# First attention: GpSimd's four transfers of routed rows set apart and one step later, VectorE's routing work a slot later

## The edit

GpSimd no longer sends the rows of batch s-3 in one block; it sends those of batch s-4, one transfer at a time, between the remainders, the reciprocal deviation and the rotation, and the rotation now stands ahead of the routing's reciprocal deviation. On VectorE the pieces of "choose" and "number" and the residual stand later among the maxima, and the statistics one unit after the residual. TensorE's prefix product moves from slot 6 to 8 and the output product from slot 10 to 11. The last batch's rows are sent after the loop.

```diff
     def pool_scatter(self, pool, chain, b, w, by_act=False):
+        self.pool_numbers(pool, chain, b, w, by_act)
+        for k in range(TPB * TOPK):
+            self.pool_put(pool, w, k)
+
+    def pool_numbers(self, pool, chain, b, w, by_act=False):
         if self.clean and is_first(b):
             pool.wait_ge(self.keep.s_slots_clean, 16 * (E + 1))
         wait(pool, self.norm.s_out if by_act else self.norm.s_second, b + 1)
         wait(pool, self.s_rows, b + 1)
         chain(self.nc.gpsimd.tensor_tensor(self.rows[:, w, :], self.rows0[:, w, :], self.keep.no_rows[:, :], ALU.add))
-        for k in range(TPB * TOPK):
-            pool.indirect_dma_start(
-                self.slots, bass.IndirectOffsetOnAxis(ap=self.rows[:, w, k:k + 1].bitcast(U32), axis=0),
-                self.norm.out[:, w, k // TOPK, k % TOPK, :], None).then_inc(self.s_scat[w], 16)
+
+    def pool_put(self, pool, w, k):
+        pool.indirect_dma_start(
+            self.slots, bass.IndirectOffsetOnAxis(ap=self.rows[:, w, k:k + 1].bitcast(U32), axis=0),
+            self.norm.out[:, w, k // TOPK, k % TOPK, :], None).then_inc(self.s_scat[w], 16)
...
             def causal_step(s, u):          # GpSimd
                 v = 1 - u
+                def put(k):
+                    if has(s - 4):
+                        route.pool_put(pool, u, k)
                 if has(s + 1):
                     left_of_a(s + 1, v)
+                if has(s - 4):
+                    route.pool_numbers(pool, chain, s - 4, u)
+                put(0)
                 if has(s + 1):
                     left_of_b(s + 1, v)
+                put(1)
                 if has(s + 3):
                     norm.pool_rstd(pool, s + 3, v)
-                if has(s - 3):
-                    route.pool_scatter(pool, chain, s - 3, v)
+                put(2)
+                if has(s + 2):
+                    rotate(s + 2, u)
+                put(3)
                 if has(s - 2):
                     route.norm.pool_rstd(pool, s - 2, u)
-                if has(s + 2):
-                    rotate(s + 2, u)
                 chain.restart()
...
-            if not causal:
-                route.pool_scatter(pool, chain, BATCHES - 1, 1, True)
+            route.pool_scatter(pool, chain, BATCHES - 1, 1, not causal)
...
                 add(1, 1)                   # VectorE
-                do(choose, 0)
                 if has(s + 1):
                     split_b(s + 1, v)
-                do(choose, 1)
                 maxima(5, 6)
-                do(choose, 2)
                 if has(s - 2):
                     divide(s - 2, 1)
+                do(stats, 0)
+                maxima(6, 7)
+                do(choose, 0)
+                do(stats, 1)
+                do(choose, 1)
+                maxima(7, 8)
+                do(choose, 2)
+                do(stats, 2)
                 do(choose, 3)
-                maxima(6, 7)
                 do(choose, 4)
-                do(stats, 0)
-                maxima(7, 8)
-                do(stats, 1)
-                do(number, 0)
-                do(stats, 2)
                 maxima(8, 9)
                 if has(s):
                     max_rows(s, u, 0)
-                do(number, 1)
                 maxima(9, 10)
-                do(number, 2)
                 if has(s + 1):
                     split_c(s + 1, v)
+                do(number, 0)
+                maxima(10, 11)
+                do(number, 1)
+                do(number, 2)
+                maxima(11, 12)
                 do(number, 3)
-                maxima(10, 11)
-                do(number, 4)
-                maxima(11, 12)
-                maxima(12, 13)
+                maxima(12, 14)
                 if has(s - 2):
                     residual(s - 2)
+                maxima(14, 15)
+                if has(s - 2):
                     route_stats(s - 2, u)
-                maxima(13, 16)
+                maxima(15, 16)
...
-                    if n == 6 and has(s - 3):       # TensorE
-                        route.pe_P(pe, s - 3, v, psP)
                     if n == 7 and has(s - 2):
                         divided(s - 2)
                     if n == 7 and has(s + 2):
                         project(s + 2, 1)
-                    if n == 10 and has(s - 2):
+                    if n == 8 and has(s - 3):
+                        route.pe_P(pe, s - 3, v, psP)
+                    if n == 11 and has(s - 2):
                         output(s - 2)
```

## The program it belongs to

```python
x = x + 0.5 * _L0_ffn_ref(_layernorm(x), ...)
x = x + _L0_attn_ref(_layernorm(x), ...)        # the attention that the change acts on: 16 batches, 256 tokens, 16 heads of 8
x = x + 0.5 * _L0_ffn_ref(_layernorm(x), ...)   # its routing is worked out inside that attention
...
# inside _L0_attn_ref
q_rot, k_rot = _rotate(q, cos, sin), _rotate(k, cos, sin)
scores = einsum('bhqd,bhkd->bhqk', q_rot, k_rot) / sqrt(dh) + decay_bias   # masked to the causal half
out = einsum('bhqk,bhkd->bhqd', softmax(scores), v) @ Wo.T
# inside _L0_ffn_ref
logits = tokens @ wg
idx1, idx2 = the two largest of each token
loc1 = cumsum(mask1) - mask1                    # the place of a token in its expert's list
loc2 = cumsum(mask2) - mask2 + sum(mask1)
disp = zeros((E * C, D)).at[f1].add(tokens * keep1).at[f2].add(tokens * keep2)
```

## Where the time went without the edit

| what | us |
|---|---|
| median of 3 runs (1742.04 to 1743.03) | 1742.55 |
| profiled execution | 1747.89 |
| its span in the profile | 1746.1 |
| four steps of the first attention, 492.49 to 587.20 | 94.71 |
| TensorE, VectorE, ScalarE, GpSimd busy in these four | 81.10, 78.05, 67.30, 48.37 |
| rotation of one step on GpSimd (first of its six operations starts at 534.83, last ends at 539.15) | 4.3 |
| the second projection of that step, out of PSUM on ScalarE | 526.73 to 527.31 |
| the four transfers of one step on GpSimd (529.26 to 534.11) | 4.9 |

### One profiled run, no edit

How to read it: one execution, slowest core, us unless ns; L and a number is a source line. 1 busy time by engine, 2 the same in 40 slices (tenths; PEclk the granted TensorE clock), 3 DMA queues, 4 the chain that set the end, 5 groups by cost and what they waited for, 6 DMA issues and landing times. The chain is left out here.

```text
span 1746.1 us, 36015 instructions
## 1 busy us (share of the span) xinstructions
PE 1276.3 (73%) x11206; PEld 881.2 (50%) x11206; DVE 1092.7 (63%) x4011; ACT 759.3 (43%) x1558; POOL 878.1 (50%) x1164
## 2 busy tenths in 40 slices
PE   3339955988888884999233996588888888849980
PEld 2239952555555552898122885234344444327870
DVE  6632226788888763222785554578888898744555
ACT  1112223876766752222011222268777778632220
POOL 5745544344455523355575676333554555335770
PEclk9999985999999996899555998579988899969995
DMA  9412225555000000222322785000000000007865
GB/s 283 130 40 72 73 73 113 126 129 122 24 27 12 14 14 19 58 70 64 93 73 87 219 247 178 18 13 14 26 14 22 24 6 14 18 21 220 239 203 146
DMA packets 105375, 146.64 MB, mean 84 GB/s; under 512 B 14192, under 2 KB 84336, under 8 KB 105264
## 3 DMA queue, kind: packets, MB, share of 16 engines
q1 hardware_dynamic: 85824, 107.33, 23.3%
q0 software_dynamic: 17408, 35.82, 6.0%
q10 hardware_dynamic: 2032, 2.10, 0.4%
HBM read 80.79 MB, written 64.40 MB: 83 GB/s over the span
## 5 line engine op out<-in xcount | busy, mean ns | idle before, releaser
L1135 DVE TENSOR_REDUCE a_mx<-a_psS 128x2 f32<-128x512 f32 (+1 forms) x512 | 311.9, 617 | 50.9 <-PE a_psS L1763 45.0
L1545 ACT ACTIVATE a_PT<-a_psE 128x512 f32<-128x512 f32 (+1 forms) x512 | 271.6, 547 | 111.0 <-PE a_psE L1811 107.1
L1763 PE MATMUL a_psS<-a_KT,a_QT 54*128 54x256 bf16 (+1 forms) x1024 | 182.3, 274 | 45.2 <-DVE a_mx L1135 33.7
L1811 PE MATMUL a_psE<-a_QM,a_KT 56*128 56x256 bf16 (+1 forms) x1024 | 181.3, 269 | 15.5 <-issue 9.4
L2326 POOL DMA_INDIRECT slots_y<-e_y,e_ids x160 | 155.3, 971 | 46.6 <-issue 24.4
L2247 PE MATMUL e_psH<-e_rowsT,e_w 128*128 128x256 f32 x640 | 157.9, 391 | 8.0 <-DMA e_w<-in_pack 6.5
L1835 PE MATMUL a_psV<-a_PT,a_vx 128*32 128x256 f32 (+1 forms) x2048 | 162.0, 388 | 0.0
L2161 POOL DMA_INDIRECT slots_y<-e_y,e_ids x128 | 124.2, 970 | 48.6 <-POOL e_ids L2159 29.1
L2278 ACT ACTIVATE e_sg<-e_psH,e_w 128x256 f32<-128x256 f32 x160 | 67.1, 470 | 183.3 <-PE e_psH L2247 181.3
L2125 ACT ACTIVATE e_hT<-e_psH 128x1024 f32<-128x1024 f32 x64 | 65.5, 1023 | 185.3 <-PE e_psH L2097 185.3
L2097 PE MATMUL e_psH<-e_rowsT,kept_w 128*128 128x256 f32 x512 | 128.7, 397 | 2.6 <-DVE e_rowsT L2142 2.6
(11 more groups left out here) (354 smaller groups left out, 3052.7 us busy)
## 6 DMA issues: line engine op xcount, KB each, us to landing
e_w<-in_pack SPq DMA_DIRECT2D x80, 450.0 KB, 3.8
slots_x<-tail SPq DMA_DIRECT2D x8, 2193.0 KB, 14.0
e_rows<-slots_x SPq DMA_DIRECT2D x80, 129.0 KB, 2.5
e_rows<-spans_x SPq DMA_DIRECT2D x64, 129.0 KB, 2.1
a_got<-slots_y SPq DMA_DIRECT2D x32, 256.0 KB
t_got<-slots_y SPq DMA_DIRECT2D x32, 256.0 KB, 2.9
slots_y<-e_y,e_ids POOLq DMA_INDIRECT x288, 2.2
spans_x<-tail SPq DMA_DIRECT2D x4, 1032.0 KB, 16.9
```

The source lines that it names most:

```text
L1135: nc.vector.tensor_reduce(mx[u][:, t, 4 * g + r:4 * g + r + 3:2], psS[c % 2][:, :, 0:cols], AX, ALU.max).then_inc(s_max, 1)
L1545: nc.scalar.activation(PT[:, c % 4, :, q0:SEQ], psE[c % 2][:, :, q0:SEQ], ACT.Exp).then_inc(s_e, 1)
L1763: ins = nc.tensor.matmul(psS[c % 2][:, hh, 0:cols], QT[u][64 * r:64 * r + MAXR, k, t * P:(t + 1) * P], KT[u][64 * r:64 * r + MAXR, k, 0:co ...
L1811: ins = nc.tensor.matmul(psE[c % 2][:, hh, q0:SEQ], KT[u][64 * r:64 * r + MAXR + 2, k, kt * P:(kt + 1) * P], QM[u][64 * r:64 * r + MAXR + ...
```

## A guess before measuring

No engine was taken as full where the change acts: TensorE and VectorE hold each other up, VectorE bounding a step's second half. 16 + 4 - 2 = 18 us off 1742.55 gave 1725 us, range 1711 to 1739.

## Measured

Run time went up by 0.97%.

The changed kernel took 1762.39 us (median; 1759.77 to 1767.90), the kernel before 1746.47 over all its runs: a ratio of 1.0097, with a 95% interval of 1.0082 to 1.0112. It is about 1% slower, where 1725 us was forecast. The profiled execution took 1762.54 us, its span is 1760.7.

The account below looks back on a forecast made before the run.

Parts of the forecast that it names:

- VectorE's waits for the logits, the residual's product and the counts: VectorE's routing: all three waits go, 2.45 us a step; half counts, 1.2 us over 13 steps, 16 us off.
- The tail would win 4 us: Last steps: VectorE's 5.8 us wait in two steps for the reciprocal deviation goes with transfers a step later; 4 us off.
- The rotation, landing among the counting pieces: GpSimd's rotation leaves the turn of the step and slows VectorE's counting pieces instead; 2 us taken off the gain.
- The opposite case of the forecast: Last transfer holds up the buffer, rotation slows ten or so counting pieces by 0.45 us each: about 1752 us; slower 0.13.
- The later transfers would land in time: GpSimd's last transfer, behind the 4.3 us rotation, is issued some 5 us before VectorE wants the buffer at 538.

## Afterwards

### Why the prediction was wrong

**The main cause.** The kernel became slower because the rotation on GpSimd moved beside VectorE's copies. A cast that takes 0.29 us took 2.99 us in each of the eight looped steps, held through four products of the rotation, and the copy behind it 0.65 instead of 0.17. That is 3.2 us of a step, on the path: TensorE then stood for 3.56 to 3.66 us. With the rotation put back to the end of GpSimd's step, and all the rest of the change kept, the kernel took 1740.58 us instead of 1762.39. With the casts moved one unit earlier the next copy was held in their place, 2.46 us, and the kernel took 1767.44. With a gap of 0.07 us behind each product the cast took 0.93 us and the kernel 1752.39. The kernel before took 1744.93 beside these.

**The clock came on top.** Towards the end of each such stop the granted clock fell to 0.50 and stayed there for some 6 us. TensorE was busy for 22.2 us of a changed step, against 19.9 to 20.0 us in steps at the full clock: 2.2 us. A rough account starts from 22.9 us, the step of the kernel with the rotation put back, at the full clock: plus 3.2 for the held copies, plus 2.2 for the clock, less 1.5 for three operations at the turn of the step that the rotation no longer slows there (0.74 to 0.23, 0.67 to 0.16 and 1.09 to 0.60 us), makes 26.8 of the measured 27.3. The parts overlap in time, so this is an estimate from the rows.

Point by point:

- *VectorE's waits for the logits, the residual's product and the counts, 2.45 us a step, would go, and half of that would reach the end: 16 us.* This term failed too, though it did not turn the sign. With the rotation put back to the end of GpSimd's step all three waits did go, but 1.4 us a step came back at once as a wait of the second division for its transposes (6.3 us in four steps, 0.7 before). At the full clock a step fell from 23.45 to 22.9 us: some 0.55 us, not 1.2. Three of that kernel's steps ran at a clock of 0.80 or 0.81, so its twelve steps from step 2 to step 13 took 285.8 us in all, where the kernel before took 282.0. Its gain of 4.4 us (1740.58 against 1744.93) was thus not won in the steps, as far as the one trace shows, but in the tail. With VectorE's and TensorE's part alone the kernel did not gain at all (1752.40 us): later row numbers delayed transfers and rotation, and VectorE waited 1.1 us a step for the rotated operands.
- *The tail would win 4 us, because the reciprocal deviation no longer stands behind the transfers.* Right: that wait fell from 5.8 to 1.5 us. The tail, from GpSimd's first remainder of the last batch to the next stage, fell from 85.5 to 76.8 us, by 8.7; the wait accounts for 4.3 of them, and the rest was not followed up. With GpSimd's old order and the rest of the change the wait was 7.9 us and the tail 88.2.
- *The rotation, landing among the counting pieces, would cost 2 us in all.* This is the step that failed, and it turned the sign. The estimate took 0.45 us, one small operation held for part of one product, as the price of a meeting, and 2 us in all, 0.15 us for each of 13 steps, without counting the meetings. It looked at the counting pieces, most of which were hardly slowed. It missed the two casts in the same slot, and that a cast or copy can be held through four products in a row: 2.99 us instead of 0.29. Eight looped steps at 3.2 us are 26 us, before the clock. The opposite case of the forecast, 1752 us by many counting pieces slowed a little and a held buffer, named the right engine pair, with the same small price for each meeting.
- *The later transfers would land in time.* Right: in the step shown the last one was issued at 551.79 us, and the buffer's first writer ran at 562.38 in 0.16 us, without a wait.

From GpSimd's first remainder of step 2 to that of step 14, the last batch's, the steps took 310.2 us instead of 282.0 (330.17 to 640.36 against 330.46 to 612.43), 28.2 more. The tail gave 8.7 back. The next stage thus began 19.3 us later. The whole span grew by 14.6; the rest came back in stages whose code is the same, and was not followed up.

The Trainium skill, on the page "SBUF — State Buffer", section "Who interferes with whom", says that VectorE and GpSimd share one pair of SBUF ports, that copies and casts can take it, and that the second to issue blocks fully. The changed kernel's trace agrees in step 3, where the cast started 0.06 us ahead of the first product, took its 0.29 us, and the product took 0.83 instead of 0.75. It agrees less in the looped steps: there the cast was the one that was held, though it started 0.02 us ahead, as far as the trace resolves that. That section has the pair held for one instruction, and here a cast was held for four, 2.99 us, so the measurement decides.

### What to carry to other kernels

Before a run of GpSimd operations is moved, list what VectorE does in the slot where it will land, and look first for copies and casts from SBUF to SBUF: here one of 0.29 us took 2.99. Either keep such a run where VectorE works on PSUM (its copies out of PSUM took 0.69 us beside the rotation and without it), or break it up by gaps, which was only a part of the cure here: 1752.39 us, against 1762.39 without gaps and 1744.93 before. A wait that is won in the middle of a step counts only as far as the next reader's operand is ready: here 1.4 of 2.45 us came back at once.

### What the runs showed of the hardware that was not expected

- GpSimd's four products of a rotation followed each other without a gap. In the looped steps a VectorE cast that started 0.02 us ahead of the first (changed kernel), or a copy that started 0.31 to 0.40 us into it (kernel with the casts moved one unit earlier), was held until the fourth had ended, 2.45 to 2.99 us. It got in where GpSimd waited for its own result (549.42 + 0.73 to 550.23, 0.08 us).
- This is not the whole rule. A copy that came up later in the first product, 0.48 to 0.51 us into it, took 0.26 to 0.35 us, and so got in when that product ended, although the second followed without a gap: in steps 3 and 13 of the changed kernel, and in seven steps of the kernel with VectorE's and TensorE's part alone, four of them looped. In the changed kernel the copy at 550.34 was held for 0.65 us, through the fifth product, although the sixth followed without a gap. In its step 12, behind the loop, the same cast with the same lead of 0.02 us took only 0.93 us. In the kernel before, a small operation with two inputs took 0.68 us beside the same products. What decides between one product and four stays open.
- The granted clock fell to 0.50 at the end of a TensorE stop of 3.56 to 3.66 us in each of the eight looped steps, but it also fell without such a stop. With the rotation put back to the end of GpSimd's step it fell, in a step of 26.37 us, about 1.5 us after a stop of 1.48 us, while TensorE was busy. What sets the moment was not found.
